# Causal attention stage: value products of two chunks of keys in one burst on TensorE

### Which function is being tuned?

```python
q, k, v = (split(q), split(k), split(v))          # 16 heads of 16
scores = jnp.einsum('bhqd,bhkd->bhqk', q, k)
causal = jnp.tril(jnp.ones((s, s), bool))
scores = jnp.where(causal, scores, neg)
attn = jax.nn.softmax(scores, axis=-1)
ctx = jnp.einsum('bhqk,bhkd->bhqd', attn, v)
...
hidden = resid + (ctx @ o_w + o_b)
```

### What was edited?

The masked stage keeps its order. In the causal stage the values of the two chunks before come together, in every even slot from the second on; odd slots have none. At the end the values of the last two chunks follow each other.

```diff
                 yield "chunk", 1
                 yield from (("score", item) for item in self.quarter(slot, 2))
-                if slot >= self.lag:
+                if self.masked and slot >= self.lag:
                     yield "values", slot - self.lag
+                if not self.masked and slot and slot % 2 == 0:
+                    yield "values", slot - 2
+                    yield "values", slot - 1
                 if self.shifts_in(slot) is not None:
                     yield "shifts", self.shifts_in(slot)
...
                 if self.masked:
                     yield self.chunks, "probs", self.chunks - 1
-                    yield self.chunks, "values", self.chunks - 2
+                yield self.chunks, "values", self.chunks - 2
                 yield self.chunks, "values", self.chunks - 1
```

### What does the profiler show before the change?

The page is one execution under the profiler, slowest core; times in us unless marked ns, Lnnn a source line. Parts: engine busy times, 40 slices in busy tenths (PEclk is TensorE's granted clock), DMA queues, the critical chain, the costliest instruction groups (busy, mean ns, idle before and its releaser), DMA issues. The chain is left out here.

```text
span 2213.5 us, 28969 instructions
## 1 busy us (share of the span) xinstructions
PE 1742.1 (79%) x9640; PEld 837.7 (38%) x9640; DVE 1454.6 (66%) x3924; ACT 1140.5 (52%) x1434; POOL 826.1 (37%) x542
## 2 busy tenths in 40 slices
PE   5989747878878878888876755999999995299990
PEld 4556522222322232223222332433333324188880
DVE  6232449999999999999984744888898825111112
ACT  1221123878777878787886313666666670022220
POOL 3066042666566656666665521101001001500005
PEclk9999968999999999999998768999999996599995
DMA  5966164223322332232200296000000002155544
GB/s 157 119 224 220 42 212 118 76 76 99 97 72 73 104 92 71 74 106 81 74 25 8 84 136 80 21 18 18 9 18 9 1 2 84 56 182 189 189 142 119
DMA packets 136902, 197.98 MB, mean 89 GB/s; under 512 B 13921, under 2 KB 107497, under 8 KB 136766
## 3 DMA queue, kind: packets, MB, share of 16 engines
q1 hardware_dynamic: 132414, 185.20, 30.7%
q0 software_dynamic: 4352, 11.09, 1.6%
HBM read 157.73 MB, written 39.69 MB: 89 GB/s over the span
## 5 line engine op out<-in xcount | busy, mean ns | idle before, releaser
L590 PE MATMUL pT<-k_mem,qm_mem 115*128 115x400 bf16 (+5 forms) x1106 | 369.6, 350 | 121.7 <-DVE xnT L748 65.9
L615 PE MATMUL pS<-qm_mem,k_mem 115*128 115x512 bf16 (+2 forms) x1472 | 425.1, 368 | 3.2 <-ACT probsT_mem L693 1.1
L703 ACT ACTIVATE probsT_mem<-probsT_mem 128x1024 f32<-128x1024 f32 (+1 forms) x416 | 415.0, 1050 | 0.0
L748 DVE CUSTOM_DVE_ANT_0 pT<-pT,k_mem 128x400 f32<-128x400 f32 (+1 forms) x682 | 390.2, 599 | 28.5 <-PE pT L590 28.1
L630 PE MATMUL pV<-probsT_mem,v_aug 128*17 128x512 f32 (+4 forms) x2944 | 368.9, 573 | 13.6 <-ACT probsT_mem L703 12.2
L886 POOL TENSOR_TENSOR probsT_mem<-probsT_mem,x_mem 128x1024 f32<-128x1024 f32 x128 | 303.1, 2368 | 164.0 <-ACT probsT_mem L691 160.6
L693 ACT ACTIVATE probsT_mem<-pS 128x1024 f32<-128x1024 f32 (+3 forms) x320 | 273.1, 896 | 170.8 <-PE pS L618 88.3
L691 ACT ACTIVATE probsT_mem<-pS 128x1024 f32<-128x1024 f32 (+1 forms) x208 | 213.0, 1024 | 142.0 <-PE pS L615 139.6
L590 PEld LDWEIGHTS pT<-k_mem,qm_mem 115*128 115x128 bf16 x1106 | 100.8, 97 | 430.0 <-DVE xnT L748 209.3
L886 POOL TENSOR_TENSOR probsT_mem<-probsT_mem,xnT 128x1024 f32<-128x1024 f32 (+1 forms) x80 | 189.3, 2367 | 110.6 <-ACT probsT_mem L691 106.1
L590 PE MATMUL pM<-k_mem,qm_mem 115*128 115x400 bf16 (+5 forms) x558 | 195.8, 351 | 41.3 <-DVE xnT L748 34.0
(11 more groups left out here) (222 smaller groups left out, 2362.1 us busy)
## 6 DMA issues: line engine op xcount, KB each, us to landing
k_mem<-in_L_ffn_fc_w SPq DMA_DIRECT2D x32, 1024.0 KB, 8.2
k_mem<-mask SPq DMA_DIRECT2D x64, 400.5 KB, 3.2
k_mem<-mask SPq DMA_DIRECT2D x64, 400.0 KB, 3.2
k_mem<-in_mask_1x1xSxS_fk SPq DMA_DIRECT2D x16, 800.5 KB, 4.5
mask<-k_mem SPq DMA_DIRECT2D x16, 800.5 KB, 4.2
xnT<-mask SPq DMA_DIRECT2D x48, 256.0 KB, 3.0
qm_mem<-cq_parts SPq DMA_DIRECT2D x112, 64.0 KB, 2.9
k_mem<-fk_parts SPq DMA_DIRECT2D x28, 256.0 KB, 16.8
```

Of the source, the lines that this page charges most:

```text
L590: pe.matmul(y_bank(k)[:, 0:w], st.q[0:CROWS, n % 3, r, tq * P:(tq + 1) * P], st.keys[0:CROWS, GH * g + r, start:start + w], start=True, st ...
L615: mm = pe.matmul(pS[0:rows, r, 0:QB - off], st.keys[0:CROWS, GH * g + r, kt * P:kt * P + rows], st.q[0:CROWS, n % 3, r, off:QB], start=Tru ...
L703: act.activation(out, out, ACT.Exp, scale=-1.0).then_inc(st.probs, 1)
L748: dve.tensor_tensor_reduce(scores, scores, mask, 1.0, FAR, ALU.add, ALU.min, out)\
```

### What were the times without the change?

| | before |
|---|---|
| median of 3 runs | 2217.58 us (2214.72 to 2221.38) |
| profiled execution, its own time | 2215.19 us |
| its span | 2213.5 us |
| TensorE busy | 1742.1 us (79%) |
| VectorE busy | 1454.6 us (66%) |
| ScalarE busy | 1140.5 us (52%) |
| value matmuls L630, both stages | 2944, 368.9 us |
| minima L751 | 253, mean 682 ns |

### Did it help?

The edit cost 0.75% of the run time.

| | before | after |
|---|---|---|
| median | 2219.74 us (5 runs) | 2236.21 us (5 runs) |
| profiled execution, its span | 2213.5 us | 2236.6 us |
| TensorE busy | 1742.1 us | 1755.3 us |
| VectorE busy | 1454.6 us | 1450.3 us |
| body of the causal stage | 425.7 us | 436.9 us |

The ratio is 1.0075, with a 95% interval from 1.0055 to 1.0096: 16.5 us slower. (The median of before has two more runs than the three known at the time of the prediction, and rose with them from 2217.58 us.) The page's lines of after have numbers that are higher by 3: L593 are the items, L618 and L621 the scores, L633 the values, L696 the exponentials, L751 and L754 the minima.

The account below looks back on a forecast made before the run. The prediction took TensorE to set the causal stage's pace, ScalarE its last block. About +2 us in the body and about +5 in the last block summed to +7 us: 2224 us, range 2204 to 2243.

Parts of the forecast that it names:

- TensorE sets the pace in the causal stage: Causal stage, 1680 to 1740 us: TensorE busy 59.05 of 60 us, so cheaper TensorE work shows if VectorE and ScalarE keep up.
- A pair saves about 0.21 us of switches between score and value matmuls: TensorE, causal stage: each two bursts made one save about 0.21 us, over 80 pairs 17 us at most.
- VectorE runs dry in the longer burst, since three banks hold its items: Joined burst: VectorE has at best 1.7 us of work, next item after about 2.6; 0.8 us idle, pair 5.9 against 5.6.
- Partly filled banks and narrow items on the diagonal make the loss smaller, to about 2 us in the body: Body of the causal stage: these reduce VectorE's idle, giving no change to 0.2 us a pair lost, about +2 us.
- The last block loses some 0.8 us a pair, about 5 us, on ScalarE: Last block: odd chunk's scores come about 1.2 us after ScalarE runs dry; 0.8 us more per pair over six or seven.
- The strongest way to the other side: Causal stage: three banks and score tile's halves bridge the burst, 0.21 us saved in some 70 pairs, near 2204 us; faster 0.27.

### Why the prediction had the direction right and the body's size wrong

The words used here: an item is a score matmul of TensorE into one of three banks, out of which VectorE takes the minimum; a burst is the value matmuls of one chunk of keys, or of two when joined; a pair is the work from one joined burst to the next, two chunks with their items; the body is the causal stage between its first two blocks and its last.

The main cause of the outcome: joining the two bursts keeps TensorE for 1.9 us from making anything that VectorE and ScalarE could work on, and both run dry. In the body of the causal stage VectorE holds the pace for that reason (+11.2 us), in the last block ScalarE (+5.5 us). The median went from 2219.74 to 2236.21 us, 16.5 more.

*TensorE sets the pace in the causal stage.* True of its busy share in the stretch that the prediction read (59.05 of 60 us before), but not of the whole stage. With the minima cut to a quarter of their columns, the order of before gained 10 us (2205.82 against 2216.11 us beside it), though its items are listed with only 4.9 us of waits for VectorE. From 1620.5 to 1646 us, in a block with five or six items a chunk in place of four, VectorE was busy 24.55 of 25.50 us. Under "Identifying the Most-Contended Engine" in its page "Perfetto Trace Analysis" the Trainium skill says that the busy share of matmuls is not a good measure of how close TensorE is to its limit, because pipelined instructions look smaller in the trace. This trace agrees that the share misleads: after the change TensorE is still busy 57.45 of 60 us, while a pair of chunks takes 5.68 in place of 5.42 us. Here, though, the matmuls look larger than they are: a score matmul of 512 columns is drawn with 0.38 us, and the next can start 0.22 us after it.

*A pair saves about 0.21 us of switches between score and value matmuls.* Right. The joined burst hands over after 1.85 us where two took 0.99 each, and one entry of 0.09 is gone. With both the minima and the exponentials cut, a pair takes 5.40 us joined and 5.63 not, and the joined order is 10.4 us faster (2190.47 against 2200.84 us). In "Key Properties" of its page "TensorEngine Tiling (Array Packing)" the Trainium skill says that a change of tiling mode drains TensorE. The value matmuls run in column tiles and the scores don't, so the 0.23 us of one exit and one entry fit that; but the value matmuls also are in float32 and the scores in bfloat16, and no run separates the two.

*VectorE runs dry in the longer burst, since three banks hold its items.* The mechanism was right. The prediction estimated 0.8 us of idle a pair; behind the joined bursts of the last blocks of the body VectorE idled 0.95 to 1.68 us. With the minima cut, the joined order costs 2.5 us over the same cut in the order of before, in place of 16.5: VectorE's work is where the body's loss came from. With the exponentials halved instead, the body is as long as without that cut (436.9 us), so ScalarE didn't hold it.

*Partly filled banks and narrow items on the diagonal make the loss smaller, to about 2 us in the body.* This is the step that failed. The body lost 11.2 us over 68 pairs, 0.16 a pair, near the upper end of the 0 to 0.2 us that the prediction allowed. For a pair of full items its sum gave a loss of 0.3 us, and 0.20 was measured (5.63 to 5.83 us). The discount on it had no row behind it and goes the other way for narrow items: a pair with four items of 384 columns lost 0.26 us (5.42 to 5.68), one with four of 256 columns 0.41 (5.20 to 5.61). Four items of 256 columns made the pair 0.43 us shorter in the order of before and only 0.22 shorter joined. A banked item that is narrow also gives VectorE less to do in the burst, which may be the reason; no run isolates it. At the change of blocks ahead of the last but one the two pairs gained instead (11.7 us joined, 12.1 not), which lowers the mean.

*The last block loses some 0.8 us a pair, about 5 us, on ScalarE.* Right: 1.30 us of idle after every four exponentials (1.2 forecast), 5.08 us a pair in place of 4.22, and 5.5 us in all. With the exponentials halved the block lost 1.7 us.

What the prediction lacked is a second chain behind the first. With the minima cut, the saving of some 14 us in the body that the switches promise came out at 3.0: a pair still took 5.73 us, now because the even chunk's scores wait for the odd chunk's exponentials, which the joined burst delays. Only with both engines relieved did the saving show (10.7 us in the body). The strongest way to the other side, that banks and score tile bridge the burst, would have needed both engines to be faster.

The forecast of 2224 us lay 12 us under the measured median: 9 of them are the body, 2 the median of before, which rose from 2217.58 to 2219.74 us with two more runs. That the range (2204 to 2243) held the result is owed to its width, as the body lost five times what was forecast for it.

In the two traces with halved exponentials the block ahead of the body was 3.1 and 5.3 us longer with joined bursts than without. Most of that is the wait of TensorE for a DMA transfer into `qm_mem` in that block (21.4 against 18.5 us, and 21.5 against 17.3). With nothing cut the same wait was shorter with joined bursts (17.9 against 19.9 us), so it doesn't follow the order of the bursts; what sets it stays open.

### What carries over to other kernels?

Before grouping work on the busiest engine to save switches, compare the silence that the group makes for each consumer with the work that the consumer has in its buffers at that moment. Here the last item before a joined burst was made by 1690.91 us; VectorE had minima to take until 1692.16, 1.25 us, but could start on the next item only at 1693.11, 2.2 us after it. If the silence is longer, the consumer's idle time is a price of each group, and it can exceed the switch that is saved when the consumer is nearly as busy as the engine that is grouped: here VectorE was busy 50.66 and TensorE 59.05 of 60 us, and a pair lost 0.2 to 0.4 us net of a saving of 0.23. Relieve one engine at a time and then both: a second chain may stand right behind the first.

### What was not expected of the hardware?

TensorE's listed waits undercount. The items of the order of before show 4.9 us of waits for VectorE, but with shorter minima its body fell from 425.7 to 413.8 us. An item's matmul is drawn with 0.38 us and the next starts 0.22 us after it, so a wait of up to 0.16 us can lie under the drawn end (an inference from these two numbers). The busy times bear it out: in the body TensorE's fell from 404.8 to 398.3 us with the same 2748 matmuls, so 6.5 of the 11.9 us had been drawn as work. And a minimum over 128 columns took 289 ns in the mean where one over 512 took 682: a quarter of the columns, but 42% of the time.
